# Node stage of a gated graph layer: sums for means in the squares, beta added onto x, variances moved

**Profile.** The page is one execution under the profiler, slowest core; times in us unless marked ns, Lnnn a source line. Parts: engine busy times, 40 slices in busy tenths (PEclk is TensorE's granted clock), DMA queues, the critical chain, the costliest instruction groups (busy, mean ns, idle before and its releaser), DMA issues. The chain is left out here.

```text
span 2528.1 us, 48435 instructions
## 1 busy us (share of the span) xinstructions
PE 2136.1 (84%) x13972; PEld 1822.5 (72%) x13972; DVE 1910.7 (76%) x5083; ACT 1419.2 (56%) x3398; POOL 1493.8 (59%) x1048
## 2 busy tenths in 40 slices
PE   4567679999999999999675888888888888888883
PEld 2244458998999999898564777777777777777773
DVE  5987765565566556565332999999999999999997
ACT  1044433333333333333211788888888888888887
POOL 1022244777777777777542666666666666666665
PEclk9999989999999999999887999999999999999997
DMA  8999999777777777777667999999999999999994
GB/s 324 393 393 395 395 391 321 139 144 135 139 142 142 137 139 141 140 136 138 120 100 222 290 319 315 322 307 324 310 324 309 322 314 318 318 312 324 309 324 124
DMA packets 210725, 645.53 MB, mean 255 GB/s; under 512 B 19760, under 2 KB 72242, under 8 KB 198190
## 3 DMA queue, kind: packets, MB, share of 16 engines
q1 hardware_dynamic: 149570, 465.43, 47.3%
q0 software_dynamic: 61120, 179.69, 39.5%
HBM read 310.86 MB, written 282.80 MB: 235 GB/s over the span
## 5 line engine op out<-in xcount | busy, mean ns | idle before, releaser
L404 POOL DMA_INDIRECT xe<-in_x_dram,gidx x392 | 392.4, 1001 | 165.4 <-issue 140.1
L1060 POOL TENSOR_TENSOR new<-x_in,cand 128x1024 f32<-128x1024 f32 x98 | 231.7, 2364 | 351.2 <-ACT cand L1101 351.2
L416 POOL DMA_INDIRECT sums<-total,sidx x196 | 313.4, 1599 | 159.6 <-DMA sums<-total,sidx 66.7
L518 ACT ACTIVATE sig<-hid_ps 128x512 f32<-128x512 f32 x98 | 58.6, 598 | 548.5 <-PE hid_ps L680 548.5
L1183 PE MATMUL nrz_ps<-hh_lo,nxt_hi 128*128 128x512 f32 x784 | 310.8, 396 | 0.0
L1183 PE MATMUL nrz_ps<-hh_hi,nxt_lo 128*128 128x512 f32 x784 | 310.6, 396 | 0.0
L1183 PE MATMUL nrz_ps<-hh_hi,nxt_hi 128*128 128x512 f32 x784 | 310.0, 395 | 0.0
L873 DVE SCALAR_TENSOR_TENSOR hid<-hid_ps,inv,sig 128x256 f32<-128x256 f32 x196 | 85.8, 479 | 218.7 <-ACT sig L518 218.7
L1224 DVE TENSOR_TENSOR rz<-nrz_ps,g_in 128x1024 f32<-128x1024 f32 x196 | 238.1, 1215 | 7.1 <-PE h_ps L1184 7.1
L1064 POOL TENSOR_TENSOR new<-new,rz 128x1024 f32<-128x1024 f32 x98 | 236.9, 2417 | 7.7
L1110 ACT ACTIVATE squares<-new,less 128x256 f32<-128x256 f32 x392 | 194.9, 499 | 69.1 <-DVE less L1243 69.1
(11 more groups left out here) (176 smaller groups left out, 6978.5 us busy)
## 6 DMA issues: line engine op xcount, KB each, us to landing
sums<-fill SPq DMA_DIRECT2D x131, 1152.0 KB, 5.8
g_in<-sums SPq DMA_DIRECT2D x97, 1536.0 KB, 8.9
x_beta<-beta_b SPq DMA_DIRECT2D x98, 512.0 KB, 5.4
x_in<-in_x_dram SPq DMA_DIRECT2D x97, 512.0 KB, 5.9
x_beta<-in_x_dram POOLq DMA_DIRECT2D x97, 512.0 KB, 5.9
out_dram<-result SPq DMA_DIRECT2D x97, 512.0 KB, 3.0
xe<-in_x_dram,gidx POOLq DMA_INDIRECT x392, 3.7
sums<-total,sidx POOLq DMA_INDIRECT x196, 6.0
```

Of the source, the lines that this page charges most:

```text
L404: pool.indirect_dma_start(out=xe[:, t.slot4, j, :], out_offset=None, in_=x[:, :], in_offset=bass.IndirectOffsetOnAxis(ap=gidx[:, t.slot4, ...
L416: pool.indirect_dma_start(out=sums[:, :], in_=total[:, t.total_slot, tile, :], in_offset=None, out_offset=bass.IndirectOffsetOnAxis(ap=sid ...
L1060: pool.tensor_tensor(new[:, t.slot], x_in[:, t.slot4], cand[:, t.slot], ALU.subtract).then_inc(diff_set, 1)
```

**Old kernel.**

| | us |
|---|---|
| median of three runs | 2528.03 |
| lowest and highest | 2526.09, 2528.79 |
| the profiled execution's own time | 2529.93 |
| span of the profile | 2528.1 |
| VectorE busy, 1600 to 2400 us | 382.34 and 382.12 in each 400 |
| TensorE busy, same stretches | 352.21 and 352.76 in each 400 |
| ScalarE busy, same stretches | 348.28 and 346.81 in each 400 |
| GpSimd busy, same stretches | 257.26 and 254.45 in each 400 |

**Computes.**

```python
gi = agg @ w_ih.T + b_ih
gh = x @ w_hh.T + b_hh
i_r, i_z, i_n = jnp.split(gi, 3, axis=-1)
h_r, h_z, h_n = jnp.split(gh, 3, axis=-1)
r = jax.nn.sigmoid(i_r + h_r)
z = jax.nn.sigmoid(i_z + h_z)
n = jnp.tanh(i_n + r * h_n)
x_new = (1.0 - z) * n + z * x
mu = jnp.mean(x_new, axis=-1, keepdims=True)
var = jnp.var(x_new, axis=-1, keepdims=True)
y = gamma * (x_new - mu) / jnp.sqrt(var + 1e-05) + beta
x = _layernorm(x + y, axis=-1)
```

**Patch.** The squares are taken of (sum - 256 * row) in place of (row - mean), with the variance's factor changed to 1/256^3, so ScalarE waits for the state's sum and not for its mean. The instruction for the result's mean is gone, and the shift is formed from the sum. `variances` stands ahead of the second `reset` in VectorE's step. `x_beta` is gone: a buffer `beta4` is filled once, and GpSimd's queue adds it onto the block of x in place, after the difference has read x. For this `x_in` has eight slots in place of four, and the loop is unrolled by eight.

```diff
--- before.py
+++ after.py
@@ class Turn
+    @property
+    def slot8(self):
+        return self.c % 8
...
+    @property
+    def use8(self):
+        return self.unroll // 8 * self.i + self.c // 8
@@ -938,21 +946,20 @@
         def sem(name):
             return ctx.enter_context(nc.semaphore(name))
 
-        x_in = sb("x_in", [P, 4, ROWS, D], F32)
+        x_in = sb("x_in", [P, 8, ROWS, D], F32)
         g_in = sb("g_in", [P, 4, ROWS, G3], F32)
         xt_hi = sb("nxt_hi", [P, 2, KD, BLOCK], F32R)
         xt_lo = sb("nxt_lo", [P, 2, KD, BLOCK], F32R)
         rz = sb("rz", [P, 2, ROWS, RZ], F32)
         cand = sb("cand", [P, 2, ROWS, D], F32)
         new = sb("new", [P, 2, ROWS, D], F32)
-        x_beta = sb("x_beta", [P, 4, ROWS, D], F32)
+        beta4 = sb("beta4", [P, ROWS, D], F32)
         resid = sb("resid", [P, 4, ROWS, D], F32)
         result = sb("result", [P, 2, ROWS, D], F32)
         squares = sb("squares", [P, 2, ROWS, D], F32)
         sum1 = sb("sum1", [P, 2, ROWS], F32)
         sum2 = sb("sum2", [P, 2, ROWS], F32)
         less1 = sb("less1", [P, 2, ROWS], F32)
-        less2 = sb("less2", [P, 2, ROWS], F32)
 
         spread = sb("spread", [P, 2, 2, ROWS], F32)
         var_eps = sb("var_eps", [P, 2, 2, ROWS], F32)
@@ -968,10 +975,12 @@
         h_ps = [psum("h_ps0", [P, 2, D]), psum("h_ps1", [P, 2, D])]
         gamma_ps = rows_ps[:, 0]
 
-        x_landed = [sem(f"x_landed{s}") for s in range(4)]
+        x_landed = [sem(f"x_landed{s}") for s in range(8)]
+        beta_set = sem("beta_set")
         g_landed = [sem(f"g_landed{s}") for s in range(4)]
         stored = [sem("stored0"), sem("stored1")]
         half_set = sem("half_set")
+        pool_passed = sem("node_pool_passed")
         spread_clear = sem("spread_clear")
         rows_kept = sem("rows_kept")
         x_turned = sem("x_turned")
@@ -985,14 +994,12 @@
         cand_set = sem("cand_set")
         diff_set = sem("diff_set")
         zdiff_set = sem("zdiff_set")
-        beta_laid = [sem(f"beta_laid{s}") for s in range(4)]
-        x_added = [sem(f"x_added{s}") for s in range(4)]
+        beta_added = [sem(f"beta_added{s}") for s in range(4)]
         new_set = sem("new_set")
         less1_set = sem("less1_set")
         scaled_set = sem("scaled_set")
         squared1_set = sem("squared1_set")
         resid_set = sem("resid_set")
-        less2_set = sem("less2_set")
         squared2_set = sem("squared2_set")
         var_set = sem("var_set")
         rstd_set = sem("rstd_set")
@@ -1006,16 +1013,16 @@
             return peeled is None or 0 <= peeled - behind < blocks
 
         def steps(engine, step):
-            turns(engine, step, 6, blocks - 4, blocks + 4, UNROLL)
+            turns(engine, step, 6, blocks - 4, blocks + 4, 8)
 
         block = ctx.enter_context(nc.Block())
 
         @block.sync
         def _(sp):
             def load(t, parts):
-                if not t.below(4):
-                    sp.wait_ge(diff_set, t.n - 3)
-                sp.dma_start(x_in[0:parts, t.slot4], rows_of(x, t.n, parts)).then_inc(x_landed[t.slot4], 16)
+                if not t.below(8):
+                    sp.wait_ge(resid_set, t.n - 7)
+                sp.dma_start(x_in[0:parts, t.slot8], rows_of(x, t.n, parts)).then_inc(x_landed[t.slot8], 16)
                 if not t.below(4):
                     sp.wait_ge(pre_set, t.n - 3)
                 sp.dma_start(g_in[0:parts, t.slot4], rows_of(sums, t.n, parts)).then_inc(g_landed[t.slot4], 16)
@@ -1023,25 +1030,15 @@
             def store(t, parts):
                 sp.wait_ge(result_set, t.n + 1)
                 sp.dma_start(rows_of(out, t.n, parts), result[0:parts, t.slot]).then_inc(stored[t.slot], 16)
-
-            def lay_beta(t):
-                if not t.below(4):
-                    sp.wait_ge(resid_set, t.n - 3)
-                sp.dma_start(x_beta[:, t.slot4], beta_b[:].unsqueeze(1).to_broadcast([P, ROWS, D])
-                             ).then_inc(beta_laid[t.slot4], 16)
 
             def step(t, peeled):
                 if peeled == 0:
                     load(t, P)
                     load(t.at(1), P)
-                    lay_beta(t)
-                    lay_beta(t.at(1))
                 if live(peeled, -2):
                     load(t.at(2), last_parts if peeled == blocks - 3 else P)
                 if live(peeled, 4):
                     store(t.at(-4), last_parts if peeled == blocks + 3 else P)
-                if live(peeled, -2):
-                    lay_beta(t.at(2))
 
             steps(sp, step)
             sp.wait_ge(stored[0], 16 * ((blocks + 1) // 2))
@@ -1057,32 +1054,34 @@
                 if not t.below(2):
                     pool.wait_ge(squared1_set, t.n - 1)
                     pool.wait_ge(scaled_set, t.n - 1)
-                pool.tensor_tensor(new[:, t.slot], x_in[:, t.slot4], cand[:, t.slot], ALU.subtract).then_inc(diff_set, 1)
+                pool.tensor_tensor(new[:, t.slot], x_in[:, t.slot8], cand[:, t.slot], ALU.subtract).then_inc(diff_set, 1)
 
             def gate_difference(t):
                 pool.wait_ge(diff_set, t.n + 1)
                 pool.tensor_tensor(new[:, t.slot], new[:, t.slot], rz[:, t.slot, :, D:], ALU.mult).then_inc(zdiff_set, 1)
 
-            def add_x(t, parts):
-
-                pool.wait_ge(beta_laid[t.slot4], 16 * (t.use4 + 1))
-                pool.dma_start(x_beta[0:parts, t.slot4], rows_of(x, t.n, parts), accum_op=ALU.add
-                               ).then_inc(x_added[t.slot4], 16)
+            gate = Gate(pool, pool_passed)
+
+            def add_beta(t):
+
+                pool.wait_ge(diff_set, t.n + 1)
+                gate.take_waits()
+                pool.dma_start(x_in[:, t.slot8], beta4[:], accum_op=ALU.add).then_inc(beta_added[t.slot4], 16)
 
             def root(t):
                 pool.wait_ge(var_set, t.n - 1)
                 pool.tensor_tensor(rstd[:, t.slot], var_eps[:, t.slot], minus_half[:], ALU.pow).then_inc(rstd_set, 1)
 
             def step(t, peeled):
-                if peeled == 0:
-                    add_x(t, P)
+                if peeled == 1:
+                    pool.wait_ge(beta_set, 1)
                 if live(peeled, 1):
                     difference(t.at(-1))
                     gate_difference(t.at(-1))
                 if peeled is None or 2 <= peeled < blocks + 3:
                     root(t)
-                if live(peeled, -1):
-                    add_x(t.at(1), last_parts if peeled == blocks - 2 else P)
+                if live(peeled, 1):
+                    add_beta(t.at(-1))
 
             steps(pool, step)
 
@@ -1105,19 +1104,20 @@
                 act.activation(rz[:, t.slot, 2 * h:2 * h + 2], rz[:, t.slot, 2 * h:2 * h + 2],
                                ACT.Sigmoid).then_inc(gates_set, 1)
 
-            def squares_of(which, rows, less, sums_of):
+            def squares_of(which, rows, sums, spread_of):
+
                 for j in range(ROWS):
-                    ins = act.activation(squares[:, which, j], rows[:, j], ACT.Square, bias=less[:, j:j + 1],
-                                         accum_out=sums_of[:, j:j + 1])
+                    ins = act.activation(squares[:, which, j], rows[:, j], ACT.Square, bias=sums[:, j:j + 1],
+                                         scale=-float(D), accum_out=spread_of[:, j:j + 1])
                 return ins
 
             def square_state(t):
-                act.wait_ge(less1_set, t.n + 1)
-                squares_of(0, new[:, t.slot], less1[:, t.slot], spread[:, t.at(2).slot, 0]).then_inc(squared1_set, 1)
+                act.wait_ge(new_set, t.n + 1)
+                squares_of(0, new[:, t.slot], sum1[:, t.slot], spread[:, t.at(2).slot, 0]).then_inc(squared1_set, 1)
 
             def square_result(t):
-                act.wait_ge(less2_set, t.n + 1)
-                squares_of(1, resid[:, t.slot4], less2[:, t.slot], spread[:, t.at(3).slot, 1]).then_inc(squared2_set, 1)
+                act.wait_ge(resid_set, t.n + 1)
+                squares_of(1, resid[:, t.slot4], sum2[:, t.slot], spread[:, t.at(3).slot, 1]).then_inc(squared2_set, 1)
 
             def normalise(t):
                 act.wait_ge(shift_set, t.n + 1)
@@ -1132,6 +1132,7 @@
                 if peeled == 0:
                     high_x(t, 0)
                     high_x(t, 1)
+                    act.copy(beta4[:], beta_b[:].unsqueeze(1).to_broadcast([P, ROWS, D])).then_inc(beta_set, 1)
                 if live(peeled, -1):
                     high_x(t.at(1), 0)
                 if live(peeled, 1):
@@ -1159,13 +1160,13 @@
         def _(pe):
             def turn_x(t, h):
                 if h == 0:
-                    pe.wait_ge(x_landed[t.slot4], 16 * (t.use4 + 1))
+                    pe.wait_ge(x_landed[t.slot8], 16 * (t.use8 + 1))
                 if h or not t.below(1):
                     pe.wait_ge(xt_lo_set, 2 * t.n + h)
                 for jj in range(2):
                     for k in range(KD):
```

(16 more changed lines are left out.)

**Effect.** New time over old: 1.0085, so slower.

| | kernel before | changed kernel |
|---|---|---|
| median of six runs, us | 2528.17 | 2549.37 |
| lowest and highest, us | 2526.09, 2531.43 | 2545.80, 2552.53 |
| ratio, 95% interval | | 1.0085 [1.0072, 1.0098] |
| the profiled execution's own time, its span, us | 2529.93, 2528.1 | 2551.57, 2547.9 |
| period of most blocks in the node stage, us | 11.59 | 11.66 |

What follows compares the result with a forecast made beforehand. VectorE was taken to set the node stage's period: 0.30 us at the shift plus 0.10 us for the result's mean, 11.58 to 11.18 us. Over 98 blocks that is 39 us: 2528 - 39 = 2489 us, between 2481 and 2502.

Steps and rivals of the forecast that it cites:

- the result's mean: VectorE, between the residual's end at 2014.58 and the add at 2014.68: without this instruction 0.10 us go per block.
- With the variances ahead of the second reset they are there before 2010.37: GpSimd's product ends at 2010.37 but its power starts at 2010.98, awaiting the variances; moved earlier, they would be ready.
- The power itself did come early: GpSimd's power would end near 2012.2, before VectorE is through with the state's mean at 2012.47.
- the idle time at the shift: VectorE, done with the state's mean, idles 0.30 us until the power is done; this would go in each block.
- the freed DMA traffic and the earlier loads: Claimed to lie off the path in the node stage, with no gain counted for them.
- The way to the other side: Beta's add, if taking 12.5 us, lands too late for the residual: period about 13 us, some 2660 us; slower: 0.06.

**Why the prediction was wrong.**

The kernel became 0.85% slower, 2549.4 us against 2528.2, where 2489 us were predicted. The arithmetic of the change did what was forecast and more; two costs that the forecast did not have outweighed it, an instruction of VectorE held by GpSimd in every block and idle time of VectorE at each turn of the longer loop.

**The step that failed: "With the variances ahead of the second reset they are there before 2010.37", at no cost to VectorE.** The prediction moved an instruction of 0.16 us to a place where GpSimd's product of 128x1024 is still running, and took its length along. There the instruction, a `tensor_scalar` of eight numbers a partition from SBUF to SBUF, took 0.89 us, ended 0.03 us after the product, and held VectorE's in-order queue for 0.73 us. This is the main cause: in every ordinary block 0.66 us were won (11.59 to 10.93) and 0.73 us lost by the hold (10.93 to 11.66). Formed in the same place by an instruction that reads epsilon as a second tensor from PSUM, the variances took 0.15 us, the period fell from 11.66 to 10.93 us, and the ratio to the kernel before went from 1.0085 to 0.9875, about 53 us. The move of the variances alone, in the kernel before, cost 28 us (2562.7 against 2534.3 us). The Trainium skill, page "SBUF — State Buffer", section "Who interferes with whom", says that `tensor_scalar` can run in a mode that takes the pair of ports that VectorE shares with GpSimd, that whoever comes second is blocked for the whole instruction of the other, and that an instruction with at most one input in SBUF outside these modes does not contend. For the product the trace agrees: 0.89 us against 0.15 us. For GpSimd's power of 128x8 it does not: in 96 blocks of the kernel before, VectorE's `tensor_scalar` for the state's mean, 128x4 from SBUF to SBUF, stands within the power's recorded 1.76 us and takes 0.17 us. So it was this product that held VectorE, and not whatever GpSimd runs. The power itself did come early, as forecast: it starts 0.11 us after the product in place of 0.61 us, and the idle time at the shift is gone. But VectorE, which was nearly the limit already, paid 0.73 us for it.

**What was left out: the loop of eight blocks.** The prediction named the freed DMA traffic and the earlier loads as off the path and the beta add as a risk, and put the loop of eight blocks at nothing without a word. At each turn VectorE stood idle ahead of its first instruction, 1.7 to 2.3 us in the changed kernel, which made ten long blocks and, through TensorE's clock, some longer ones behind them: 15 us. The kernel before with nothing changed but the loop of eight took 2574.8 us against 2534.3, and 2578.6 us when VectorE's loop alone was of eight. So it is the length of VectorE's loop. In each of the kernels with it the code queue, a DMA queue that the profile marks as one for instructions, moved 72 or 73 packets where it moved 21 without. Their times in the traces fit: between 1500 and 2400 us the kernel before has none, and in each of 50 turns, ten in each of the five kernels with the long loop, one packet of 8 KB ends while VectorE stands idle, and VectorE goes on 1.2 to 1.9 us after that. That VectorE waits for its code to be loaded again is inferred from this; no run changed the loading alone. VectorE has 31 recorded instructions a block in the kernel before (1069 in 400 us of 11.59 us each), which makes 124 in four blocks; the changed kernel has one fewer a block, 240 in eight, registers and branches not counted. The Trainium skill, page "Advanced Engine Details and Errata", section "ISA Cache", gives the engines other than TensorE two cache lines of 256 instructions each; the runs tried two lengths only, and do not show where the limit lies.

**Why the turn costs less in the changed kernel than alone.** With the loop of eight alone a turn cost 4.3 us. In part the two costs hide one another: a VectorE that comes late to the variances is no longer held there, which gives back up to 0.73 us, and a turn that idled 1.79 us made its block only 1.14 us longer, one of 2.27 us made it 1.63 us longer. The idle time itself also differs: 3.8 to 4.7 us with the loop of eight alone, 3.2 to 4.8 us in the changed kernel with the variances put back, 2.5 to 3.0 us with the other form of the variances, 1.7 to 2.3 us in the changed kernel. It does not follow the DMA share (0.93, 0.87, 0.88, 0.85). It ends in all of them shortly after the code packet, so it is this packet that comes sooner in some than in others. In the first two VectorE waits for the power just ahead of the shift in each block and in the last two it does not; whether that is the reason was not tried and stays open.

**What was right, and its sizes.** The forecast took 0.40 us off each block, from 11.58 to 11.18 us. The idle time at the shift and the result's mean were the right things to remove. They were mis-sized downward: 0.40 us at the shift where 0.30 was taken, since the shift also no longer stands apart from the mean, and 0.20 us for the result's mean where 0.10 was taken, since its wait for the last residual goes too. The kernel before with this arithmetic, the loop of four and the variances in the harmless form ran at 10.93 us a block, below the 11.18 forecast, and took 2465.5 us, ratio 0.9755. It still laid and added `x_beta`, and with the beta part, the loop of eight and the harmless form the ordinary blocks took the same 10.93 us. So the whole gain comes from the arithmetic and the order on VectorE, and none is owed to the beta part, which brought only the need for the loop of eight.

**The way to the other side** that the prediction named, a beta add that lands too late, did not happen: from issue to landing it took 7.8 us in the median, and no residual waited for it between 1600 and 2400 us. The room was not large: in the changed kernel with the variances put back it took 11.3 us, and VectorE waited for it nine times in that stretch, 2.8 us in all.

**What to carry to other kernels.**

When an instruction is moved to another place in an engine's order, its length must not be taken along from the old place: ask what the other engines run there, above all whether GpSimd runs a long elementwise instruction beside a `tensor_scalar` of VectorE, however small that is. An engine that is the limit pays in full for such a hold, and a second input from PSUM can be enough to avoid it. When a change enlarges a loop body, look for idle time at the turn, and for packets of the code queue in it; check the longest period, not only the usual one.

**What the runs showed of the hardware.**

- A `tensor_scalar` of 128x8 float32 in SBUF took 0.16 us with GpSimd free and 0.89 us while GpSimd multiplied 128x1024; a `scalar_tensor_tensor` of the same size with one input in PSUM took 0.15 us in the same place. GpSimd's power of 128x8 did not hold a `tensor_scalar` of 128x4: 0.17 us in 96 blocks.
- VectorE idled 1.7 to 4.8 us at each turn of a loop of 240 to 248 recorded instructions, and not visibly at the turn of one of 124. A code packet of 8 KB ended 1.2 to 1.9 us before VectorE went on, at each of 50 turns.
- At one turn, after 2.69 us without work, TensorE went from the granted clock 1.00 to 0.50 for some 6 us; a 128x512 matmul took 0.63 us there against 0.40 us.
- The DMA engines showed busy shares of 1.02 at 336 GB/s in the fastest kernel without becoming its limit; the share of 0.97 in the kernel before had not been a sign of one either.
